# An LSTM step on Trainium2: gate tanh in the layout of the matmul, hidden state transposed at the end

## The chip, the cores and the metric

One core of a Trainium2 chip runs the whole kernel. The metric is the device time of one launch in microseconds (us). All data is fp32.

## What is computed

```
xz = x @ Wx + b                                  # x: 16 x 256 x 256 (batch, time, width)
for t in range(256):                             # one LSTM layer, 256 steps in sequence
    i, f, o, g = split(xz[:, t] + h @ Wh, 4)     # h: 16 x 256, starts as cond; c starts as 0
    c = sigmoid(f) * c + sigmoid(i) * tanh(g)
    h = sigmoid(o) * tanh(c);  hs[:, t] = h
x = x + hs
# adapter: rank-8 factors a1, b1, a2, b2 for each batch row, made from cond by layernorm and two layers
mid = gelu(x @ base_down + (x @ a2) @ b2^T)
x = x + mid @ base_up^T + (mid @ b1) @ a1^T
```

The 256 LSTM steps depend on one another: h of one step is an operand of the next step's matmuls. The adapter works on whole blocks of tokens and has no such chain.

## The kernel before

Time is cut into 32 blocks of 8 steps (`TB = 8`), 256 steps in all. Each engine has its own program, written out in order of execution, and the engines meet through semaphores. An engine never takes a later instruction before an earlier one, so a wait holds up all that stands behind it on the same engine.

One step goes as follows (sigmoids are computed as tanh, with factors of 2 folded into weights and scales). The 256 hidden units are split into two halves, m = 0 and m = 1, of 128 units, and a half into four groups of 32 units, which go to the four quadrants of 32 partitions.

- TensorE (lines 654 to 673): the stationary operand is h, 128 units by 16 batch rows, and the moving one a slice of `wh`. The result lies with the batch on partitions: in quadrant j, rows 32j to 32j+15 are the batch and the columns are gates by 32 units. `z_bank[0]` and `z_bank[1]` hold i, f and g of a half (96 columns) and `o_bank` holds gate o of both halves (64 columns). Each sum has two parts, kc = 0 (the first half of h) and kc = 1 (the second). `order` is the list of (kc, m), each pair being 8 matmuls as the chip runs them (4 quadrants in two passes). Behind these 48 matmuls, the step's share of other work follows on TensorE: projection of x for two blocks ahead (line 492), and pieces of the adapter of an earlier block (lines 503 to 549).
- VectorE (lines 810 to 871): `turn` transposes each 32x32 block of a z bank (96 columns), so that units lie on partitions and the 16 batch rows are columns. `turn_o` does the same for the 64 columns of gate o. Then `cell_products` (32 columns: both products of a half), `new_cell` (16 columns) and `new_hidden` (16 columns, straight into `h_t`, from which TensorE loads its weights). At the end of a step stands at most one larger operation of the other work.
- ScalarE (lines 403 to 454): `gates_of(m)` is tanh of 48 columns (3 gates by 16 batch rows), then `tanh_o` (32 columns), `tanh_cell(0)`, `seed_bank(0)`, `tanh_cell(1)`, `seed_bank(1)`, `seed_o`. A seed copies the next step's projection from SBUF into the PSUM bank (96 or 64 columns), onto which the matmuls accumulate. `tanc`, the tanh of the cell, lies in PSUM.
- GpSimd adds h to x once a block (`add_h`), and SyncE issues all DMAs.

At s = 0 of a block VectorE also waits for `xp_ready`, an addition of GpSimd two blocks back, ahead of the step's first operation. Lines 655 to 659 have the waits of TensorE for the two halves of h (`ht_ready`).

Of the kernel before, what the change touches and what calls it, by code (L numbers as in the profile page):

```python
# [20 lines left out]
ALU = mybir.AluOpType  # L21
ACT = mybir.ActivationFunctionType
AX = mybir.AxisListType

B, T, D, H = 16, 256, 256, 256
G = 4
P = 128
NQ, NM, C = 4, 2, 32
# [5 lines left out]
GC = 3 * C  # L34
OC = NM * C
# [19 lines left out]
def lstm_adapter(nc, x, cond, Wx, Wh, b, base_up, base_down, gamma, beta, W1, bias1, W2, bias2, out):  # L55
    ctx = ExitStack()
    with ctx:
        def sb(name, shape):
            return ctx.enter_context(nc.sbuf_tensor(name, shape, F32))

        def psum(name):
            return ctx.enter_context(nc.psum_tensor(name, [P, 512], F32))

        def sem(name):
            return ctx.enter_context(nc.semaphore(name))
# [45 lines left out]
        gates = [[sb(f"gates{i}_{m}", [P, 4 * B]) for m in range(NM)] for i in range(2)]  # L111
        gate_o = sb("gate_o", [P, NM * B])
        prod = [sb(f"prod{m}", [P, 2 * B]) for m in range(NM)]
# [16 lines left out]
        tanc_bank = psum("tanc")  # L130
        tanc = [tanc_bank[:, 0:B], o_bank[:, 2 * OC:2 * OC + B]]
        zt = [z_bank[m][:, GC:2 * GC] for m in range(NM)]
        zt_o = o_bank[:, OC:2 * OC]
# [33 lines left out]
        turned = [sem(f"turned{m}") for m in both]  # L167
        turned_o = sem("turned_o")
# [147 lines left out]
        def _(act):  # L316
# [82 lines left out]
            def one_block(k, front):  # L399
                a, e, done = follower(k), early(k), follower(k.plus(-1))  # L400
                for s in range(TB):
# [4 lines left out]
                    def gates_of(m):  # L406
                        act.wait_ge(turned[m], n)
                        act.activation(gates[s % 2][m][:, 0:3 * B].rearrange("p (g b) -> p g b", b=B),  # L408
                                       zt[m].rearrange("p (g c) -> p g c", c=C)[:, :, 0:B], ACT.Tanh,
                                       scale=0.25).then_inc(gates_ready[m], 1)  # L410

                    def tanh_o():
                        act.wait_ge(turned_o, n)
                        act.activation(gate_o[:, :].rearrange("p (m b) -> p m b", b=B),  # L414
                                       zt_o.rearrange("p (m c) -> p m c", c=C)[:, :, 0:B], ACT.Tanh,
                                       scale=0.25).then_inc(gate_o_ready, 1)

                    def tanh_cell(m):
                        act.wait_ge(cell_ready[m], n)
                        act.activation(tanc[m], gates[(s + 1) % 2][m][:, 3 * B:4 * B], ACT.Tanh,  # L420
                                       scale=0.5).then_inc(tanc_ready[m], 1)
# [3 lines left out]
                    tanh_o()  # L425
                    tanh_cell(0)
                    if more:
                        act.wait_ge(gates_ready[0], n)
                        seed_bank(ahead.par, s_next, 0)
                    tanh_cell(1)  # L430
                    if more:
                        act.wait_ge(gates_ready[1], n)
                        seed_bank(ahead.par, s_next, 1)
                        act.wait_ge(gate_o_ready, n)
                        act.wait_ge(ht_ready[1], n + 1)
                        seed_o(ahead.par, s_next)
# [28 lines left out]
        def _(pe):  # L465
# [173 lines left out]
            def one_block(k, front):  # L639
# [3 lines left out]
                for s in range(TB):  # L643
# [10 lines left out]
                    order = ((0, 0), (1, 0), (0, 1), (1, 1), (0, OG), (1, OG))  # L654
# [86 lines left out]
        def _(dve):  # L741
# [32 lines left out]
            for m in both:  # L774
                dve.memset(gates[0][m][:, 3 * B:4 * B], 0.0).then_inc(zeroed, 1)
# [34 lines left out]
            def turn(m, n):  # L810
                dve.wait_ge(z_ready[m], n)
                dve.transpose(zt[m], z_bank[m][:, 0:GC]).then_inc(turned[m], 1)  # L812

            def turn_o(n):
                dve.wait_ge(zo_ready, n)
                dve.transpose(zt_o, o_bank[:, 0:OC]).then_inc(turned_o, 1)  # L816

            def cell_products(s, m, n):

                now = gates[s % 2][m]  # L820
                dve.wait_ge(gates_ready[m], n)
                dve.scalar_tensor_tensor(prod[m][:, :], now[:, 0:2 * B], 1.0, now[:, 2 * B:4 * B],  # L822
                                         ALU.add, ALU.mult).then_inc(prod_ready[m], 1)

            def new_cell(s, m, n):
                dve.wait_ge(prod_ready[m], n)
                dve.scalar_tensor_tensor(gates[(s + 1) % 2][m][:, 3 * B:4 * B], prod[m][:, B:2 * B], 0.5,  # L827
                                         prod[m][:, 0:B], ALU.mult, ALU.add).then_inc(cell_ready[m], 1)

            def new_hidden(k, s, m, n):  # L830
                if m == 0:
                    dve.wait_ge(gate_o_ready, n)
                dve.wait_ge(tanc_ready[m], n)
                dve.scalar_tensor_tensor(h_t[k.par][:, m, s, 0:B], gate_o[:, B * m:B * (m + 1)], 1.0, tanc[m],  # L834
                                         ALU.add, ALU.mult).then_inc(ht_ready[m], 1)
# [19 lines left out]
            def one_block(k, front):  # L855
                a, e, f = follower(k), early(k), k.plus(2)
                for s in range(TB):
# [3 lines left out]
                    turn(0, n)  # L861
                    turn(1, n)
                    cell_products(s, 0, n)
                    turn_o(n)
# [3 lines left out]
                    new_hidden(k, s, 0, n)  # L868
                    if s == 7 and not front and k.p == 1:
                        mask_u(last_early)  # L870
                    new_hidden(k, s, 1, n)
# [89 lines left out]
```

## Time and profile before

| what | value |
|---|---|
| median of 3 runs | 625.43 us (625.42 to 625.47) |
| the profiled execution: time, span | 625.42 us, 623.4 us |
| TensorE matmul busy | 599.6 us (96%) |
| VectorE busy | 477.0 us (77%) |
| ScalarE busy | 386.4 us (62%) |
| GpSimd busy | 38.2 us (6%) |
| mean granted TensorE clock | 0.994 |

The span is from the first to the last instruction of the profiled execution; 2.0 us of its time lie outside it. PE is TensorE's matmuls, PEld its weight loads, DVE is VectorE, ACT ScalarE and POOL GpSimd. Busy shares overlap: engines work at the same time, and matmuls are recorded longer than the distance between them, since they are pipelined. A duration of a DVE or ACT instruction runs to the end of its write, and the next one can start before that.

### The profile page before, as it was taken

What the parts mean: (1) busy time and instruction counts of PE and PEld (TensorE: products, weight loads), DVE (VectorE), ACT (ScalarE), POOL (GpSimd) and SP (SyncE); (2) the same over time, 40 slices, a digit from 0 to 9 for tenths busy, and PEclk for the clock granted to TensorE, in tenths of its full rate; (3) what the DMA queues carried; (4) which work ended last, traced back from release to release, by engine and by line L of the source; (5) the groups of instructions that cost most, each with busy time, mean ns of one, the idle gap of its engine ahead of it and who ended that gap; (6) DMA issues with size and microseconds to landing.
All of it is one profiled execution on the core that took longest, in us unless ns stands there. A gap on an engine that the chain in (4) does not pass through costs nothing.

```text
span 623.4 us, 34579 instructions
## 1 busy us (share of the span) xinstructions
PE 599.6 (96%) x14176; PEld 452.4 (73%) x14176; DVE 477.0 (77%) x2548; ACT 386.4 (62%) x2158; POOL 38.2 (6%) x78
## 2 busy tenths in 40 slices
PE   8789999999999999999999999999999999999997
PEld 5555555777777777777777777777777777777886
DVE  3566666887888888788888878888888888888773
ACT  2355555666666666666666666666666666666662
POOL 3000000000000000000000000000000000000000
PEclk9799999999999999999999999999999999999999
DMA  4893630232222123232311232322123232311201
GB/s 159 230 217 140 179 45 13 37 46 54 55 54 40 26 46 54 55 54 54 51 30 31 55 53 56 54 53 38 30 47 54 55 54 54 50 31 22 55 20 35
DMA packets 31471, 38.74 MB, mean 62 GB/s; under 512 B 3601, under 2 KB 29505, under 8 KB 30290
## 3 DMA queue, kind: packets, MB, share of 16 engines
q1 hardware_dynamic: 31282, 36.51, 27.3%
q8 instruction: 112, 1.84, 1.4%
q14 instruction: 45, 0.37, 0.2%
q0 software_dynamic: 32, 0.03, 0.0%
HBM read 15.55 MB, written 4.19 MB: 32 GB/s over the span
## 4 chain that ended last, share of the span: by engine, by line
PE 84%; DVE 11%; issue 2%; DMA 1%; SPq 0%; ACT 0%; POOL 0%; DVEq 0%; POOLq 0%; ACTq 0%
PE z L670 35%; PE x_bank L492 19%; PE aux L518 8%; PE z_o L670 7%; PE out_bank L599 4%; PE aux L525 3%; DVE z L812 3%; PE aux L503 2%; DVE prod L822 2%; DVE gates L827 2%; PE out_bank L549 2%; DVE h_t L834 2%; DVE z_o L816 2%; PE out_bank L541 1%; PE x_bank L518 1%
## 5 line engine op out<-in xcount | busy, mean ns | idle before, releaser
L670 PEld LDWEIGHTS z<-wh,h_t 128*16 128x16 f32 x8160 | 156.6, 96 | 112.6 <-DVE h_t L834 93.1
L670 PE MATMUL z<-wh,h_t 128*16 128x96 f32 x8160 | 225.2, 248 | 13.3 <-DVE h_t L834 9.6
L812 DVE STREAM_TRANSPOSE z<-z 128x96 f32<-128x96 f32 x512 | 151.2, 298 | 92.0 <-PE z L670 68.5
L408 ACT ACTIVATE gates<-z 128x48 f32<-128x48 f32 x512 | 107.6, 210 | 145.7 <-DVE z L812 117.9
L492 PE MATMUL x_bank<-wx,x_t 128*128 128x256 f32 x512 | 150.2, 397 | 0.5 <-ACT x_t L326 0.5
L332 ACT ACTIVATE z<-seed 128x96 f32<-128x96 f32 x512 | 123.7, 242 | 5.6 <-DMA seed<-proj 5.6
L670 PE MATMUL z_o<-wh,h_t 128*16 128x64 f32 x4080 | 104.7, 219 | 0.3 <-issue 0.3
L822 DVE SCALAR_TENSOR_TENSOR prod<-gates 128x32 f32<-128x32 f32 x512 | 97.6, 191 | 0.8
L492 PEld LDWEIGHTS x_bank<-wx,x_t 128*128 128x128 f32 x512 | 85.9, 197 | 11.8 <-issue 1.5
L827 DVE SCALAR_TENSOR_TENSOR gates<-prod 128x16 f32<-128x16 f32 x512 | 84.2, 164 | 8.7
L670 PEld LDWEIGHTS z_o<-wh,h_t 128*16 128x16 f32 x4080 | 80.2, 97 | 0.6 <-issue 0.5
L336 ACT ACTIVATE z_o<-seed 128x64 f32<-128x64 f32 x256 | 58.3, 228 | 33.1 <-DVE h_t L834 1.5
L414 ACT ACTIVATE gate_o<-z_o 128x32 f32<-128x32 f32 x256 | 50.5, 197 | 29.3 <-DVE z_o L816 7.4
L816 DVE STREAM_TRANSPOSE z_o<-z_o 128x64 f32<-128x64 f32 x256 | 65.7, 257 | 0.4 <-PE z_o L670 0.3
L923 POOL TENSOR_TENSOR xp<-x_t,h_t 128x128 f32<-128x128 f32 x58 | 29.4, 527 | 496.8 <-DVE h_t L834 496.8
L747 DVE TENSOR_TENSOR proj<-x_bank,b_all 128x256 f32<-128x256 f32 x128 | 53.6, 418 | 5.4 <-PE x_bank L492 5.1
L834 DVE SCALAR_TENSOR_TENSOR h_t<-gate_o,tanc 128x16 f32<-128x16 f32 x256 | 43.8, 171 | 13.2 <-ACT tanc L420 0.8
L834 DVE SCALAR_TENSOR_TENSOR h_t<-gate_o,z_o 128x16 f32<-128x16 f32 x256 | 43.7, 171 | 8.9
L420 ACT ACTIVATE tanc<-gates 128x16 f32<-128x16 f32 x256 | 46.7, 182 | 0.0
L420 ACT ACTIVATE z_o<-gates 128x16 f32<-128x16 f32 x256 | 46.0, 180 | 0.1
L518 PE MATMUL aux<-xp,down 128*128 128x128 f32 x232 | 41.1, 300 | 0.0
L541 PE MATMUL out_bank<-act_t,up_t 128*128 128x128 f32 x232 | 36.0, 278 | 0.0
(109 smaller groups left out, 438.5 us busy)
## 6 DMA issues: line engine op xcount, KB each, us to landing
seed<-proj SPq DMA_DIRECT2D x128, 128.0 KB, 4.0
w<-in_L_cond_W SPq DMA_DIRECT2D x4, 2048.0 KB, 10.0
x_nat<-in_x SPq DMA_DIRECT2D x32, 128.0 KB, 4.0
out<-y_nat SPq DMA_DIRECT2D x32, 128.0 KB, 3.8
wx<-in_L_cond_Wx SPq DMA_DIRECT2D x2, 512.0 KB, 5.1
wh<-in_L_cond_Wh SPq DMA_DIRECT2D x2, 256.0 KB, 6.2
wh<-in_L_cond_Wh SPq DMA_DIRECT2D x1, 512.0 KB, 6.2
w<-in_L_cond_W SPq DMA_DIRECT2D x1, 256.0 KB, 4.3
```

The costliest lines, as they stand in the source:

```text
L332: act.activation(z_bank[m][:, 0:GC], seed[buf][:, s, GC * m:GC * (m + 1)], ACT.Copy)\
L336: act.activation(o_bank[:, 0:OC], seed[buf][:, s, NM * GC:ZW], ACT.Copy).then_inc(seeded_o, 1)
L408: act.activation(gates[s % 2][m][:, 0:3 * B].rearrange("p (g b) -> p g b", b=B), zt[m].rearrange("p (g c) -> p g c", c=C)[:, :, 0:B], ACT. ...
L420: act.activation(tanc[m], gates[(s + 1) % 2][m][:, 3 * B:4 * B], ACT.Tanh, scale=0.5).then_inc(tanc_ready[m], 1)
L492: ins = pe.matmul(x_bank[q % 2][:, 0:XW], x_t[f.k % N_X][:, kc, :], wx[:, kc, q * XW:(q + 1) * XW], start=(kc == 0), stop=(kc == 1))
L518: ins = pe.matmul(mid_bank[a.lane][:, cols], lhs, rhs, start=(part == 0), stop=(part == 2))
L670: ins = pe.matmul(dst, h_prev[:, kc, :], rhs, start=False, stop=(kc == 1), skip_group_check=True)
L812: dve.transpose(zt[m], z_bank[m][:, 0:GC]).then_inc(turned[m], 1)
L816: dve.transpose(zt_o, o_bank[:, 0:OC]).then_inc(turned_o, 1)
L822: dve.scalar_tensor_tensor(prod[m][:, :], now[:, 0:2 * B], 1.0, now[:, 2 * B:4 * B], ALU.add, ALU.mult).then_inc(prod_ready[m], 1)
L827: dve.scalar_tensor_tensor(gates[(s + 1) % 2][m][:, 3 * B:4 * B], prod[m][:, B:2 * B], 0.5, prod[m][:, 0:B], ALU.mult, ALU.add).then_inc(c ...
L834: dve.scalar_tensor_tensor(h_t[k.par][:, m, s, 0:B], gate_o[:, B * m:B * (m + 1)], 1.0, tanc[m], ALU.add, ALU.mult).then_inc(ht_ready[m], 1)
```

## The change

The transposes of the gates on VectorE are removed (three a step, 256 columns in all). tanh is taken of the matmul's result as it lies in PSUM: 96 columns for each half, 32 for gate o of each half, in two instructions where there was one. The cell, its products and tanh of the cell stay in this layout, with 32 unit columns where there were 16 batch columns (the 16 unused rows of each quadrant hold no batch). `new_hidden` writes `hid`, and a new transpose of 32 columns for each half writes `h_t`. `tanc` moves from PSUM to SBUF. `order` on TensorE changes: the two kc = 0 parts come first, then the two kc = 1 parts. `seed_o` no longer waits for `ht_ready[1]`. On ScalarE the order is gates 0, gates 1, o 0, tanh of cell 0, o 1, seed 0, tanh of cell 1, seed 1, seed o; on VectorE it is products 0, cell 0, products 1, cell 1, hidden 0, transpose 0, hidden 1, transpose 1.

```diff
@@ -108,9 +108,11 @@
 
         h_first = sb("h_first", [P, NM, B])
 
-        gates = [[sb(f"gates{i}_{m}", [P, 4 * B]) for m in range(NM)] for i in range(2)]
-        gate_o = sb("gate_o", [P, NM * B])
-        prod = [sb(f"prod{m}", [P, 2 * B]) for m in range(NM)]
+        gates = [[sb(f"gates{i}_{m}", [P, GC + C]) for m in range(NM)] for i in range(2)]
+        gate_o = sb("gate_o", [P, OC])
+        prod = [sb(f"prod{m}", [P, 2 * C]) for m in range(NM)]
+        tanc = [sb(f"tanc{m}", [P, C]) for m in range(NM)]
+        hid = [sb(f"hid{m}", [P, C]) for m in range(NM)]
         h_t = [sb(f"h_t{i}", [P, NM, TB, 32]) for i in range(2)]
 
         xp = [sb(f"xp{i}", [P, NM, P]) for i in range(2)]
@@ -127,10 +129,6 @@
         aux = psum("aux")
         out_bank = psum("out_bank")
         x_bank = [psum(f"x_bank{i}") for i in range(2)]
-        tanc_bank = psum("tanc")
-        tanc = [tanc_bank[:, 0:B], o_bank[:, 2 * OC:2 * OC + B]]
-        zt = [z_bank[m][:, GC:2 * GC] for m in range(NM)]
-        zt_o = o_bank[:, OC:2 * OC]
         mid_bank, up_bank = (aux, x_bank[0]), (out_bank, x_bank[1])
 
 
@@ -164,8 +162,7 @@
         prod_ready = [sem(f"prod_ready{m}") for m in both]
         cell_ready = [sem(f"cell_ready{m}") for m in both]
         tanc_ready = [sem(f"tanc_ready{m}") for m in both]
-        turned = [sem(f"turned{m}") for m in both]
-        turned_o = sem("turned_o")
+        hid_ready = [sem(f"hid_ready{m}") for m in both]
         ht_ready = [sem(f"ht_ready{m}") for m in both]
         xp_ready = sem("xp_ready")
         u_psum, u_ready = ([sem(f"{n}{i}") for i in lanes] for n in ("u_psum", "u_ready"))
@@ -404,26 +401,26 @@
                     ahead, s_next = (k, s + 1) if s < TB - 1 else (k.plus(1), 0)
 
                     def gates_of(m):
-                        act.wait_ge(turned[m], n)
-                        act.activation(gates[s % 2][m][:, 0:3 * B].rearrange("p (g b) -> p g b", b=B),
-                                       zt[m].rearrange("p (g c) -> p g c", c=C)[:, :, 0:B], ACT.Tanh,
+                        act.wait_ge(z_ready[m], n)
+                        act.activation(gates[s % 2][m][:, 0:GC], z_bank[m][:, 0:GC], ACT.Tanh,
                                        scale=0.25).then_inc(gates_ready[m], 1)
 
-                    def tanh_o():
-                        act.wait_ge(turned_o, n)
-                        act.activation(gate_o[:, :].rearrange("p (m b) -> p m b", b=B),
-                                       zt_o.rearrange("p (m c) -> p m c", c=C)[:, :, 0:B], ACT.Tanh,
-                                       scale=0.25).then_inc(gate_o_ready, 1)
+                    def tanh_o(m):
+
+                        cols = slice(C * m, C * (m + 1))
+                        return act.activation(gate_o[:, cols], o_bank[:, cols], ACT.Tanh, scale=0.25)
 
                     def tanh_cell(m):
                         act.wait_ge(cell_ready[m], n)
-                        act.activation(tanc[m], gates[(s + 1) % 2][m][:, 3 * B:4 * B], ACT.Tanh,
+                        act.activation(tanc[m][:, :], gates[(s + 1) % 2][m][:, GC:GC + C], ACT.Tanh,
                                        scale=0.5).then_inc(tanc_ready[m], 1)
 
                     gates_of(0)
                     gates_of(1)
-                    tanh_o()
+                    act.wait_ge(zo_ready, n)
+                    tanh_o(0)
                     tanh_cell(0)
+                    tanh_o(1).then_inc(gate_o_ready, 1)
                     if more:
                         act.wait_ge(gates_ready[0], n)
                         seed_bank(ahead.par, s_next, 0)
@@ -432,7 +429,6 @@
                         act.wait_ge(gates_ready[1], n)
                         seed_bank(ahead.par, s_next, 1)
                         act.wait_ge(gate_o_ready, n)
-                        act.wait_ge(ht_ready[1], n + 1)
                         seed_o(ahead.par, s_next)
 
                     if s == TB - 2 and (front or k.p == 0):
@@ -651,7 +647,7 @@
 
 
 
-                    order = ((0, 0), (1, 0), (0, 1), (1, 1), (0, OG), (1, OG))
+                    order = ((0, 0), (0, 1), (1, 0), (1, 1), (0, OG), (1, OG))
                     for i, (kc, m) in enumerate(order):
                         if kc not in [other[0] for other in order[:i]]:
                             pe.wait_ge(ht_ready[kc], n)
@@ -772,7 +768,7 @@
             dve.memset(zeros[:, :], 0.0).then_inc(zeroed, 1)
             dve.memset(hid_win[:, :, :], 0.0).then_inc(zeroed, 1)
             for m in both:
-                dve.memset(gates[0][m][:, 3 * B:4 * B], 0.0).then_inc(zeroed, 1)
+                dve.memset(gates[0][m][:, GC:GC + C], 0.0).then_inc(zeroed, 1)
 
             dve.wait_ge(b_psum, 1)
             dve.tensor_scalar(b_all[:, 0:2 * H], out_bank[:, :], 2.0, None, ALU.mult).then_inc(b_ready, 1)
@@ -807,32 +803,26 @@
             dve.wait_ge(consts_made, 2)
             dve.reduce_sum(own_row[:, :], ident[:, :].rearrange("p (r b) -> p b r", b=B), AX.X).then_inc(zeroed, 1)
 
-            def turn(m, n):
-                dve.wait_ge(z_ready[m], n)
-                dve.transpose(zt[m], z_bank[m][:, 0:GC]).then_inc(turned[m], 1)
-
-            def turn_o(n):
-                dve.wait_ge(zo_ready, n)
-                dve.transpose(zt_o, o_bank[:, 0:OC]).then_inc(turned_o, 1)
-
             def cell_products(s, m, n):
 
                 now = gates[s % 2][m]
                 dve.wait_ge(gates_ready[m], n)
-                dve.scalar_tensor_tensor(prod[m][:, :], now[:, 0:2 * B], 1.0, now[:, 2 * B:4 * B],
+                dve.scalar_tensor_tensor(prod[m][:, :], now[:, 0:2 * C], 1.0, now[:, 2 * C:4 * C],
                                          ALU.add, ALU.mult).then_inc(prod_ready[m], 1)
 
             def new_cell(s, m, n):
                 dve.wait_ge(prod_ready[m], n)
-                dve.scalar_tensor_tensor(gates[(s + 1) % 2][m][:, 3 * B:4 * B], prod[m][:, B:2 * B], 0.5,
-                                         prod[m][:, 0:B], ALU.mult, ALU.add).then_inc(cell_ready[m], 1)
-
-            def new_hidden(k, s, m, n):
-                if m == 0:
-                    dve.wait_ge(gate_o_ready, n)
+                dve.scalar_tensor_tensor(gates[(s + 1) % 2][m][:, GC:GC + C], prod[m][:, C:2 * C], 0.5,
+                                         prod[m][:, 0:C], ALU.mult, ALU.add).then_inc(cell_ready[m], 1)
+
+            def new_hidden(s, m, n):
                 dve.wait_ge(tanc_ready[m], n)
-                dve.scalar_tensor_tensor(h_t[k.par][:, m, s, 0:B], gate_o[:, B * m:B * (m + 1)], 1.0, tanc[m],
-                                         ALU.add, ALU.mult).then_inc(ht_ready[m], 1)
+                dve.scalar_tensor_tensor(hid[m][:, :], gate_o[:, C * m:C * (m + 1)], 1.0, tanc[m][:, :],
+                                         ALU.add, ALU.mult).then_inc(hid_ready[m], 1)
+
+            def transpose_hidden(k, s, m, n):
+                dve.wait_ge(hid_ready[m], n)
+                dve.transpose(h_t[k.par][:, m, s, :], hid[m][:, :]).then_inc(ht_ready[m], 1)
 
             def make_weights(k, s):
 
@@ -858,17 +848,16 @@
                     n = k.k * TB + (s + 1)
                     if s == 0 and k.at_least(2):
                         dve.wait_ge(xp_ready, k.k * 2 - 2)
-                    turn(0, n)
-                    turn(1, n)
                     cell_products(s, 0, n)
-                    turn_o(n)
                     new_cell(s, 0, n)
                     cell_products(s, 1, n)
                     new_cell(s, 1, n)
-                    new_hidden(k, s, 0, n)
+                    new_hidden(s, 0, n)
+                    transpose_hidden(k, s, 0, n)
                     if s == 7 and not front and k.p == 1:
                         mask_u(last_early)
-                    new_hidden(k, s, 1, n)
+                    new_hidden(s, 1, n)
+                    transpose_hidden(k, s, 1, n)
 
                     if s == 0 and a:
                         mask_u(a)
```

## Rows read from the trace of the kernel before

**Rows 1.** The page: busy times, and the chain that ended last by engine.

```profile
PE 599.6 (96%) x14176; PEld 452.4 (73%) x14176; DVE 477.0 (77%) x2548; ACT 386.4 (62%) x2158; POOL 38.2 (6%) x78
...
PE 84%; DVE 11%; issue 2%; DMA 1%; SPq 0%; ACT 0%; POOL 0%; DVEq 0%; POOLq 0%; ACTq 0%
```

**Rows 2.** Chain of waits in one step: start us, us, what.

```profile
408.97 0.94 PE z L670 x32
...
409.93 0.30 DVE z L812
```

**Rows 3.** Timeline of DVE, the next step: start us, us, instruction, [idle before].

```profile
411.15 0.17 DVE L834 SCALAR_TENSOR_TENSOR h_t<-gate_o,z_o 128x16 f32<-128x16 f32 x1
...
411.81 0.63 DVE L812 STREAM_TRANSPOSE z<-z 128x96 f32<-128x96 f32 x2 [0.15 <-PE z L670]
412.38 0.19 DVE L822 SCALAR_TENSOR_TENSOR prod<-gates 128x32 f32<-128x32 f32 x1
412.49 0.26 DVE L816 STREAM_TRANSPOSE z_o<-z_o 128x64 f32<-128x64 f32 x1
412.65 0.15 DVE L827 SCALAR_TENSOR_TENSOR gates<-prod 128x16 f32<-128x16 f32 x1
412.71 0.19 DVE L822 SCALAR_TENSOR_TENSOR prod<-gates 128x32 f32<-128x32 f32 x1
412.94 0.17 DVE L827 SCALAR_TENSOR_TENSOR gates<-prod 128x16 f32<-128x16 f32 x1
...
413.36 0.17 DVE L834 SCALAR_TENSOR_TENSOR h_t<-gate_o,z_o 128x16 f32<-128x16 f32 x1
```

**Rows 4.** Timeline of ACT in the same step.

```profile
412.14 0.54 ACT L408 ACTIVATE gates<-z 128x48 f32<-128x48 f32 x2 [0.19 <-DVE z L812]
412.78 0.20 ACT L414 ACTIVATE gate_o<-z_o 128x32 f32<-128x32 f32 x1
412.87 0.18 ACT L420 ACTIVATE tanc<-gates 128x16 f32<-128x16 f32 x1
412.98 0.25 ACT L332 ACTIVATE z<-seed 128x96 f32<-128x96 f32 x1
413.15 0.18 ACT L420 ACTIVATE z_o<-gates 128x16 f32<-128x16 f32 x1
```

**Rows 5.** Timeline of DVE: the halves of h in later steps.

```profile
415.64 0.17 DVE L834 SCALAR_TENSOR_TENSOR h_t<-gate_o,z_o 128x16 f32<-128x16 f32 x1
...
419.86 0.17 DVE L834 SCALAR_TENSOR_TENSOR h_t<-gate_o,tanc 128x16 f32<-128x16 f32 x1
420.06 0.17 DVE L834 SCALAR_TENSOR_TENSOR h_t<-gate_o,z_o 128x16 f32<-128x16 f32 x1
...
422.37 0.17 DVE L834 SCALAR_TENSOR_TENSOR h_t<-gate_o,z_o 128x16 f32<-128x16 f32 x1
...
424.68 0.17 DVE L834 SCALAR_TENSOR_TENSOR h_t<-gate_o,z_o 128x16 f32<-128x16 f32 x1
...
431.31 0.17 DVE L834 SCALAR_TENSOR_TENSOR h_t<-gate_o,z_o 128x16 f32<-128x16 f32 x1
```

**Rows 6.** Timeline of PEld: first weight load of a later step.

```profile
420.22 0.62 PEld L670 LDWEIGHTS z<-wh,h_t 128*16 128x16 f32 x32 [0.33 <-DVE h_t L834]
```

**Rows 7.** Waits, 106.6 to 612 us: who for whom, us, times, longest.

```profile
PEld z L670 <- DVE h_t L834: 78.7, 215, 0.9
```

**Rows 8.** Groups of instructions by shape: busy us, mean ns of one.

```profile
L812 DVE STREAM_TRANSPOSE z<-z 128x96 f32<-128x96 f32 x512 | 151.2, 298 | 92.0 <-PE z L670 68.5 <-POOL xp L923 6.8 <-POOL xp_early L923 0.7
...
L816 DVE STREAM_TRANSPOSE z_o<-z_o 128x64 f32<-128x64 f32 x256 | 65.7, 257 | 0.4 <-PE z_o L670 0.3
...
L326 ACT ACTIVATE x_t<-aux 128x256 f32<-128x256 f32 x32 | 11.8, 368 | 7.5 <-PE aux L470 7.4 <-issue 0.2
...
L753 DVE TENSOR_TENSOR v_own<-aux,own_row 128x128 f32<-128x128 f32 x29 | 8.2, 283 | 1.6 <-PE aux L525 1.6
...
L385 ACT ACTIVATE wx<-wx 128x512 f32<-128x512 f32 x1 | 0.6, 630 | 3.5 <-DMA wx<-in_L_cond_Wx 3.5
```


## The prediction

> **What bounds the kernel now.** I read the page first. TensorE is busy 96% and the chain that ended last is 84% PE [rows 1], which looks like a kernel bound by TensorE. The chain of waits, read in order of time, says otherwise for most steps: after the step's z matmuls it leaves TensorE for VectorE, and TensorE's 0.94 us there are wide because matmuls overlap and wait [rows 2]. So I went to the timelines of one step. The second half of h is written at 411.15 and again at 413.36: a step of 2.21 us [rows 3]. Adding its links: h ends at 411.32; the first transpose starts at 411.81, 0.49 later, and the second starts 0.33 after it (two take 0.63, one 0.30); the second tanh starts 0.33 after the second transpose and ends at 412.68 [rows 3, 4]; products at 412.71, cell at 412.94, tanh of cell at 413.15, h at 413.36 [rows 3, 4]. Each link starts 0.03 to 0.04 us after the end of the one before. It is a pure chain through half m = 1. ScalarE is level with it: o at 412.78, tanh of cell 0 at 412.87, the seed at 412.98, tanh of cell 1 at 413.15, thus gaps of 0.09, 0.11 and 0.17 between starts, where cell 1 ended at 413.11 [rows 3, 4].
>
> The starts of the second half of h over a block of eight steps give 2.28 (413.36 to 415.64), then 2.21 twice (to 420.06), 2.31 (422.37), 2.31 (424.68), and three of 2.21 (431.31): 17.95 us [rows 3, 5]. The two of 2.31 are where TensorE's other work is longest: the first weight load stands at 420.22, although half 0 of h, started at 419.86, was ready at 420.03 [rows 5, 6]. There TensorE exceeds the chain by 0.10 only. The 0.07 extra of the first step goes with the additional wait on GpSimd's addition. TensorE waits for h 215 times after 106.6 us [rows 7], in nearly all of the 28 blocks from there on. So the latency of one step decides, and TensorE has at most 0.1 us a step in reserve above it.
>
> **The change, part by part.** I count from the end of the second half of h (0) to the end of the next.
>
> Matmuls. Each (kc, m) pair is 8 matmuls, two of them being 0.33 us (the distance of the two transposes), so 0.165 each. Once the second half of h is there, only (1, 0) lies ahead of z0, as before, so z0 is readable at 0.49. z1 then needs one pair more, not two: 0.66 instead of 0.82. The price is that both kc = 0 pairs (0.33) must run before the second half comes; it now comes later behind the first (below), so this costs nothing. TensorE's work in a step is unchanged.
>
> tanh of gates, 96 columns from PSUM. 48 columns take 0.21 (0.54 for two that start 0.33 apart) and 256 take 0.368 [rows 4, 8], bounds 0.21 and 0.37; some 0.8 ns a column over 48 more gives 0.25. Gates 0 end at 0.74, gates 1 at 0.91.
>
> Products, 64 columns: 32 take 0.19, 128 of a tensor operation 0.283 [rows 3, 8], about 1.04 ns a column, so 0.225 (0.19 to 0.28). Products 0 start at 0.77; the new cell 0 follows at 1.03 (32 columns: 0.19 like the products of 32 now, 0.15 to 0.19). Here the halves collide. Products 1 could start at 0.94, but stand in VectorE's queue behind cell 0, which waits for products 0 until 1.03. Before, z1 came 0.33 after z0 and the halves interleaved; now the distance is 0.165 and a half needs 0.26 for its products. With an issue gap of 0.08 (0.06 for 16 columns, rows 3) products 1 start near 1.12 and cell 1 ends near 1.56. The order edit thus buys 0.165 on z1 and this queue takes it back.
>
> ScalarE. tanh of cell 0 starts at 1.25. Behind it now stand tanh o 1 (new there), the seed of bank 0, and then tanh of cell 1. Gaps by rows 4: 0.12 for 32 columns from SBUF (0.11 for 16), 0.09 for o, 0.17 for the seed. So tanh of cell 1 starts at 1.63, not at the 1.59 that cell 1 allows. The new wait for `zo_ready` ahead of o 0 costs nothing: z_o is complete 0.25 after z1 (two pairs of 64 columns), near 0.9, and what queues behind it is tanh of cell 0 at 1.25. Were that cover gone, each 0.1 us would be 0.1 a step.
>
> tanh of cell 1, 32 columns, SBUF to SBUF. 16 columns into PSUM take 0.18 [rows 4]; 512 columns from SBUF to SBUF take 0.63 [rows 8], less 512 x 0.83 ns leaves 0.20. I take 0.22 (0.195 to 0.24), end 1.85.
>
> Hidden 1, 32 columns: 0.19 (0.17 to 0.19), start 1.885, end 2.075. Transpose 1, 32 columns in SBUF, is a form the trace lacks. In PSUM 96 columns take 0.298 and 64 take 0.257 [rows 8]; the same slope gives 0.215. Bounds: 0.15 (the shortest DVE operation of rows 3) and 0.257. I take 0.215: it starts at 2.11 and ends at 2.325. The period is 2.325 against 2.21, +0.115. Alone, the length of the chain would have fallen: transpose of 96 out (-0.33 with its hop), z1 earlier (-0.165), transpose of 32 in (+0.25), wider operations (+0.15), about -0.10. The collisions on VectorE (+0.17) and ScalarE (+0.05) turn it round.
>
> Half 0: tanh of cell 0 ends at 1.47, hidden 0 at 1.69, its transpose at 1.94; with 0.05 and the two kc = 0 pairs TensorE is ready for kc = 1 at 2.32, ahead of 2.38 when half 1 allows it. Nothing lost there.
>
> The `seed_o` wait removed: the 64-column seed and the larger ScalarE operations after it move ahead of h 1; they were not on the chain and are not now. Evacuations, masks and residuals on VectorE stand behind transpose 1 and have 0.77 us before products 0 (0.49 before): cheaper cover than now. GpSimd's addition starts with the first half of h, as before. No DMA moves.
>
> **The sum.** Seven steps of 2.325 (the 2.31 of TensorE's two is now under the chain) and the first with its additional wait 2.385 make 18.66 us a block against 17.95: +0.71, times 28 blocks = +19.9. In the first four blocks TensorE is longer in most steps; I count the 7 steps of the first and 8 more at +0.115: +1.7. The profiled time of 625.42 us (its span of 623.4 and 2.0 outside it), which equals the median, becomes 647.0.
>
> One rule of the Trainium skill speaks for a smaller loss. "VectorE: DVE Perf Modes", section "The TRN2 errata", gives VectorE 58 cycles of fixed cost with SBUF sources and 120 with PSUM, 65 ns apart at 0.96 GHz; an estimate by that rule puts the transpose at 0.15 and the period at 2.26. The rows disagree: h with a PSUM operand takes 0.17 and the cell of the same 16 columns from SBUF 0.15 to 0.17, so I do not use it in the sum.
>
> **Rivals.**
> (a) Operations in SBUF are cheap: gates 0.245, transpose 0.17, tanh of cell 0.195. The period is 2.25, the block 5 x 2.25 + 2 x 2.31 + 2.31 = 18.18, +0.23, and with 28 blocks and +0.6 for the start 632.5 us. For it: no transposes in SBUF are in the trace. Against: ScalarE's SBUF row is dear.
> (b) Faster: the halves do not collide, because ScalarE and VectorE find gaps that I don't see (products 1 start at 0.94 rather than 1.12). Then half 1 needs 2.21 - 0.10 = 2.11; five steps gain 0.10 while the TensorE-bound three stay: -0.5 a block, 611 us. It decides where products 1 would get in ahead of cell 0; the written order puts them behind it.
> (c) TensorE hides it: a 96% busy engine sets the pace and the time stays at 625.4. For it rows 1; against it rows 2 and 7.
> (d) The unseen prices are at their upper ends (transpose 0.255, tanh of cell 0.235, larger gaps): period 2.40, block 7 x 2.40 + 2.46 = 19.26, +1.31, 664 us with the start.
>
> **How the numbers follow.** The forecast has 0.62, (a) 0.17, (b) 0.08, (c) 0.04, (d) 0.09. The forecast's own range is 640 to 655. The range reaches into (a) and part way to (d): 629 to 658. What can be told from no change in this kernel is 0.2%, 1.3 us: faster 0.09, within it 0.04, slower 0.87.
>
> **What would show it.** In the profile after: h transposes 2.3 us apart in the steps that now take 2.21; products 1 starting about 0.09 behind cell 0 and not 0.03 behind the end of gates 1; tanh of cell 1 starting 0.17 behind the seed; the transpose of 32 columns near 0.215; z1's tanh 0.165 behind z0's. VectorE's busy time falls (two transposes of 64 columns together for three of 256) though the time grows. It is wrong if the steps stay at 2.21 or less, or if products 1 follow gates 1 directly.

## The result and the profile after

The changed kernel takes 646.62 us (median of 4 runs, 644.83 to 648.85) where the kernel before takes 625.45 (4 runs, 625.42 to 628.63): a ratio of 1.033, with a 95% interval of 1.030 to 1.036. The forecast was 647.0. The profiled execution took 645.61 us, with a span of 643.6; all 21 executions of the changed kernel on record lie between 644.83 and 649.39 us.

The page of the changed kernel: busy times, the chain that ended last by engine, and its main groups (busy us, mean ns of one, idle before).

```profile
PE 604.5 (94%) x14176; PEld 450.4 (70%) x14176; DVE 430.3 (67%) x2292; ACT 412.8 (64%) x2414; POOL 38.2 (6%) x78
...
PE 63%; DVE 25%; ACT 6%; issue 4%; DMA 1%; SPq 0%; ACTq 0%; DVEq 0%
...
L810 DVE SCALAR_TENSOR_TENSOR prod<-gates 128x64 f32<-128x64 f32 x512 | 113.2, 221 | 155.5 <-ACT gates L405 140.7
L405 ACT ACTIVATE gates<-z 128x96 f32<-128x96 f32 x512 | 106.2, 250 | 149.9 <-PE z L666 149.5
...
L415 ACT ACTIVATE tanc<-gates 128x32 f32<-128x32 f32 x512 | 114.5, 224 | 48.1 <-DVE gates L815 47.8
...
L825 DVE STREAM_TRANSPOSE h_t<-hid 128x32 f32<-128x32 f32 x512 | 108.4, 212 | 17.4
L815 DVE SCALAR_TENSOR_TENSOR gates<-prod 128x32 f32<-128x32 f32 x512 | 98.1, 192 | 17.5
...
L820 DVE SCALAR_TENSOR_TENSOR hid<-gate_o,tanc 128x32 f32<-128x32 f32 x512 | 98.3, 192 | 1.2 <-ACT tanc L415 1.2
```

VectorE's busy time fell by 47 us (477.0 to 430.3) and the kernel became 20 us longer. The 47 us are not all work removed: where operations overlap, busy time counts them once. The durations of VectorE's instructions, added up one by one, fell by 77 us (578.4 to 501.4), and in the first experiment below, which removes nothing from VectorE, its busy time falls to 453.3 all the same. In the chain that ended last, PE's share fell from 84% [rows 1] to 63% and DVE and ACT took 31%: more of the time is the step's own latency.

One step on VectorE, as in [rows 3] (start us, us, instruction).

```profile
421.66 0.21 DVE L825 STREAM_TRANSPOSE h_t<-hid 128x32 f32<-128x32 f32 x1
...
422.63 0.23 DVE L810 SCALAR_TENSOR_TENSOR prod<-gates 128x64 f32<-128x64 f32 x1 [0.46 <-ACT gates L405]
422.90 0.19 DVE L815 SCALAR_TENSOR_TENSOR gates<-prod 128x32 f32<-128x32 f32 x1
423.00 0.22 DVE L810 SCALAR_TENSOR_TENSOR prod<-gates 128x64 f32<-128x64 f32 x1
423.26 0.19 DVE L815 SCALAR_TENSOR_TENSOR gates<-prod 128x32 f32<-128x32 f32 x1
...
423.61 0.21 DVE L825 STREAM_TRANSPOSE h_t<-hid 128x32 f32<-128x32 f32 x1
423.75 0.19 DVE L820 SCALAR_TENSOR_TENSOR hid<-gate_o,tanc 128x32 f32<-128x32 f32 x1
423.98 0.21 DVE L825 STREAM_TRANSPOSE h_t<-hid 128x32 f32<-128x32 f32 x1
```

The same step on ScalarE, as in [rows 4].

```profile
422.35 0.41 ACT L405 ACTIVATE gates<-z 128x96 f32<-128x96 f32 x2 [0.66 <-PE z L666]
...
423.12 0.23 ACT L415 ACTIVATE tanc<-gates 128x32 f32<-128x32 f32 x1 [0.18 <-DVE gates L815]
423.26 0.18 ACT L411 ACTIVATE gate_o<-z_o 128x32 f32<-128x32 f32 x1
423.33 0.25 ACT L329 ACTIVATE z<-seed 128x96 f32<-128x96 f32 x1
423.51 0.22 ACT L415 ACTIVATE tanc<-gates 128x32 f32<-128x32 f32 x1
```

The second half of h is written at 421.66 and again at 423.98: 2.32 us a step for 2.21. On VectorE the operations of the two halves stand one directly behind the other: products 0 (422.63), cell 0, products 1, cell 1. Gates 0 and 1 together take 0.41, so the second starts 0.16 after the first; but the second products start at 423.00, 0.10 behind cell 0 and 0.37 behind the first products. From there on half 1 stays 0.36 to 0.39 behind half 0, up to the two transposes (423.61 and 423.98). On ScalarE, o 1 and the seed lie between the two tanhs of the cell; the second starts at 423.51, 0.18 behind the seed's 423.33, while cell 1 had ended at 423.45, 0.06 before. Other hops from cell to tanh take 0.03 to 0.04.

Second half of h over a block of eight steps, as in [rows 5] (428.69 less 426.30 is the block's first step).

```profile
426.30 0.21 DVE L825 STREAM_TRANSPOSE h_t<-hid 128x32 f32<-128x32 f32 x1
...
428.69 0.21 DVE L825 STREAM_TRANSPOSE h_t<-hid 128x32 f32<-128x32 f32 x1
...
444.95 0.21 DVE L825 STREAM_TRANSPOSE h_t<-hid 128x32 f32<-128x32 f32 x1
```

The eight steps take 18.65 us (426.30 to 444.95) against 17.95: 2.39 for the first, 2.32 for all the others. The two steps a block that TensorE's other work had held at 2.31 are 2.32 like the rest.

Waits from 106.6 us to the last step, as in [rows 7].

```profile
PEld z L666 <- DVE h_t L825: 94.1, 214, 1.0
```

TensorE's idle time before z rose from 78.7 to 94.1 us.

### The profile page after: what moved, and what is told of

Read it like the earlier page. It is cut to its first block, busy times and chain, and to the rows that moved or that the text cites. A ratio compares the mean times of both kernels' runs of the same rounds, so it can differ in the third digit from the quotient of the medians.

```text
span 643.6 us, 34068 instructions
## 1 busy us (share of the span) xinstructions
PE 604.5 (94%) x14176; PEld 450.4 (70%) x14176; DVE 430.3 (67%) x2292; ACT 412.8 (64%) x2414; POOL 38.2 (6%) x78
## 4 chain that ended last, share of the span: by engine, by line
PE 63%; DVE 25%; ACT 6%; issue 4%; DMA 1%; SPq 0%; ACTq 0%; DVEq 0%
PE z L666 31%; PE x_bank L488 9%; DVE gates L815 8%; DVE prod L810 8%; PE aux L514 8%; ACT gates L405 6%; DVE h_t L825 5%; PE z_o L666 4%; PE out_bank L595 4%; DVE hid L820 3%; PE aux L499 2%; PE out_bank L545 1%; PE out_bank L537 1%; DMA seed<-proj 1%; PE x_bank L514 1%
## 5 line engine op out<-in xcount | busy, mean ns | idle before, releaser
L810 DVE SCALAR_TENSOR_TENSOR prod<-gates 128x64 f32<-128x64 f32 x512 | 113.2, 221 | 155.5 <-ACT gates L405 140.7
L405 ACT ACTIVATE gates<-z 128x96 f32<-128x96 f32 x512 | 106.2, 250 | 149.9 <-PE z L666 149.5
L415 ACT ACTIVATE tanc<-gates 128x32 f32<-128x32 f32 x512 | 114.5, 224 | 48.1 <-DVE gates L815 47.8
L825 DVE STREAM_TRANSPOSE h_t<-hid 128x32 f32<-128x32 f32 x512 | 108.4, 212 | 17.4
L815 DVE SCALAR_TENSOR_TENSOR gates<-prod 128x32 f32<-128x32 f32 x512 | 98.1, 192 | 17.5
L820 DVE SCALAR_TENSOR_TENSOR hid<-gate_o,tanc 128x32 f32<-128x32 f32 x512 | 98.3, 192 | 1.2 <-ACT tanc L415 1.2
L411 ACT ACTIVATE gate_o<-z_o 128x32 f32<-128x32 f32 x512 | 96.1, 188 | 2.4 <-PE z_o L666 2.4
L514 PEld LDWEIGHTS aux<-xp,down 128*128 128x128 f32 x232 | 30.2, 190 | 6.0 <-issue 0.2
L537 PEld LDWEIGHTS out_bank<-act_t,up_t 128*128 128x128 f32 x232 | 33.3, 204 | 0.6
L514 PE MATMUL aux<-u_own,b_t 128*128 128x128 f32 x116 | 22.6, 275 | 0.6 <-issue 0.5
```

The lines of the kernel that those rows point to most:

```text
L405: act.activation(gates[s % 2][m][:, 0:GC], z_bank[m][:, 0:GC], ACT.Tanh, scale=0.25).then_inc(gates_ready[m], 1)
L411: return act.activation(gate_o[:, cols], o_bank[:, cols], ACT.Tanh, scale=0.25)
L415: act.activation(tanc[m][:, :], gates[(s + 1) % 2][m][:, GC:GC + C], ACT.Tanh, scale=0.5).then_inc(tanc_ready[m], 1)
L514: ins = pe.matmul(mid_bank[a.lane][:, cols], lhs, rhs, start=(part == 0), stop=(part == 2))
L537: ins = pe.matmul(up_bank[a.lane][:, cols], lhs, rhs, start=(part == 0), stop=(part == 2))
L810: dve.scalar_tensor_tensor(prod[m][:, :], now[:, 0:2 * C], 1.0, now[:, 2 * C:4 * C], ALU.add, ALU.mult).then_inc(prod_ready[m], 1)
```

## The experiments

A step's length below is the distance between two writes of the second half of h outside the first step of a block. Its median over the 28 blocks behind the fourth is good to 0.01 us; single steps are longer. The ratios are to the kernel before as it ran beside each experiment: a median of 625.85 us over 7 runs for the first, second, third and fifth experiments, and of 627.13 over 17 for the four others. The diffs are shortened: `..` stands for arguments, and lines that only follow from the edit are left out.

Kernels with the same step differ by up to 6 us in time. In the profile after, the 28 blocks take 3.4 us more than 28 median blocks would (2.8 in the profile of before), and only 0.7 to 1.0 in the second, third and fourth experiments. Much of it is rare gaps in which TensorE waits for nothing that the profile shows. Behind the fourth block there is one of 1.4 us in the profile after, one of 0.5 in that of before, one of 1.1 with tanh of o 1 moved, two of 1.4 and 1.2 with tanh of the cell in PSUM, and none above 0.2 in the second, third and fourth experiments. Why one kernel has more of them than another stays open. The first four blocks and the first step of a block differ too: in the third experiment they are shorter by some 1.3 and 0.9 us in all. So the step's length tells what an edit did to the chain, and the time tells it only to some microseconds.

**The order of the matmuls alone, in the old layout**

```diff
-order = ((0, 0), (1, 0), (0, 1), (1, 1), (0, OG), (1, OG))
+order = ((0, 0), (0, 1), (1, 0), (1, 1), (0, OG), (1, OG))
```

> The kernel before with one edit of the change alone, the matmul order (0,0), (0,1), (1,0), (1,1). My theory: kc = 1 cannot start until both kc = 0 pairs have run, 0.33 us behind the first half of h, and in the old layout the first half of h comes only 0.205 us ahead of the second. So the step is set by half 0: 1.95 us from the first kc = 1 matmul to the write of half 0, plus 0.05 and 0.33, 2.33 us a step for 2.21. That is about 18.7 us a block and 648 us in all, with h_t 2.33 apart and no idle TensorE time between the kc = 0 and kc = 1 pairs. Rival A (the order is free, as the prediction had it for the new layout): 2.21 a step, 625 us. Rival B (z1 comes 0.165 us earlier and the chain of half 1 follows): down to 2.05 in the five steps that TensorE does not bind, about 605 us.

649.35 us (648.06 to 650.42), ratio 1.037 (1.035 to 1.039). Timeline of all engines, lines of one step.

```profile
430.34 0.17 DVE L834 SCALAR_TENSOR_TENSOR h_t<-gate_o,z_o 128x16 f32<-128x16 f32 x1
...
432.48 0.17 DVE L834 SCALAR_TENSOR_TENSOR h_t<-gate_o,tanc 128x16 f32<-128x16 f32 x1
...
432.68 0.17 DVE L834 SCALAR_TENSOR_TENSOR h_t<-gate_o,z_o 128x16 f32<-128x16 f32 x1
432.70 0.63 PEld L670 LDWEIGHTS z<-wh,h_t 128*16 128x16 f32 x32 [0.60 <-DVE h_t L834]
...
433.46 0.46 DVE L812 STREAM_TRANSPOSE z<-z 128x96 f32<-128x96 f32 x2 [0.28 <-PE z L670]
```

The step is 2.34 (430.34 to 432.68). Half 0 of h ends at 432.65 (432.48 plus 0.17) and TensorE begins at 432.70. The first transpose of z starts 0.76 after that, at 433.46; in the kernel before it starts 0.49 after the end of half 1 [rows 3]. z1 does come closer behind z0 (two transposes in 0.46 where they took 0.63), to no use. One edit of one line, which takes no work away and adds none, costs as much as the whole change: 23.5 us against the 625.85 that the kernel before took beside it.

**The new layout with the old order of the matmuls**

```diff
-order = ((0, 0), (0, 1), (1, 0), (1, 1), (0, OG), (1, OG))
+order = ((0, 0), (1, 0), (0, 1), (1, 1), (0, OG), (1, OG))
```

> The changed kernel with the matmul order of before, (0,0), (1,0), (0,1), (1,1). My theory: z1 then comes 0.165 us later, but the products of half 1 stood that long in VectorE's queue behind cell 0 anyway (they could start at 0.94 us behind h and started at 1.13), so they start at the same time and the step stays 2.32 us: 646 us. The wait of the products of half 1 turns from cell 0 to the tanh. Rival A (the order edit had bought its 0.165 us in this layout): 2.32 + 0.165 = 2.48 us a step, about 680 us. Rival B (the close spacing of the halves is what makes them collide, and the old spacing of 0.33 us lets them interleave without loss): 2.21 us or less, 625 us.

642.93 us (641.26 to 643.91), ratio 1.027 (1.024 to 1.030). Timelines of VectorE and of ScalarE.

```profile
430.57 0.21 DVE L825 STREAM_TRANSPOSE h_t<-hid 128x32 f32<-128x32 f32 x1
...
432.90 0.21 DVE L825 STREAM_TRANSPOSE h_t<-hid 128x32 f32<-128x32 f32 x1
...
433.87 0.23 DVE L810 SCALAR_TENSOR_TENSOR prod<-gates 128x64 f32<-128x64 f32 x1 [0.46 <-ACT gates L405]
434.13 0.19 DVE L815 SCALAR_TENSOR_TENSOR gates<-prod 128x32 f32<-128x32 f32 x1
434.24 0.22 DVE L810 SCALAR_TENSOR_TENSOR prod<-gates 128x64 f32<-128x64 f32 x1
```

```profile
433.59 0.58 ACT L405 ACTIVATE gates<-z 128x96 f32<-128x96 f32 x2 [0.36 <-PE z L666]
```

The tanhs of the gates take 0.58 together, so they stand 0.33 apart again, and gates 1 end at 434.17. The second products still start at 434.24, 0.11 behind cell 0 and 0.07 behind the end of gates 1, where a hop takes 0.03 to 0.04: VectorE's queue still decides, now by some 0.03 only. The step is 2.33 here (430.57 to 432.90) and 2.32 in the median over the blocks: unchanged, as my theory had it, and neither 2.48 nor 2.21. The time came out 3 us under the 646 of my theory, with a step of the length that it gave; TensorE's unexplained gaps are next to absent from this profile.

**Both queues lifted**

```diff
 # VectorE
 cell_products(s, 0, n)
-new_cell(s, 0, n)
 cell_products(s, 1, n)
+new_cell(s, 0, n)
 new_cell(s, 1, n)
 new_hidden(s, 0, n)
-transpose_hidden(k, s, 0, n)
 new_hidden(s, 1, n)
+transpose_hidden(k, s, 0, n)
 transpose_hidden(k, s, 1, n)
 # ScalarE
 tanh_o(0)
+tanh_o(1)
 tanh_cell(0)
-tanh_o(1)
-seed_bank(.., 0)
 tanh_cell(1)
+seed_bank(.., 0)
 seed_bank(.., 1)
```

> The changed kernel with both queues of the prediction lifted: on VectorE products 0, products 1, cell 0, cell 1, hidden 0, hidden 1, transpose 0, transpose 1; on ScalarE gates 0, gates 1, o 0, o 1, tanh of cell 0, tanh of cell 1, and then the seeds. My theory: the second half of h is then written 2.13 us after the last one, but the first half only at 1.99, 0.14 ahead of it, and both kc = 0 pairs (0.33 us) must still run ahead of kc = 1: 1.99 + 0.05 + 0.33 gives a step of 2.31 to 2.32 us, 645 us, no gain, with the wait moved to TensorE. In the profile TensorE starts at the first half of h and the kc = 1 loads no longer wait for the second. Rival (the two queues are all that costs): 2.13 to 2.15 us in the steps that TensorE's work does not bind and 2.28 to 2.31 in the three others, 17.6 us a block, 616 us.

641.73 us (640.01 to 643.16), ratio 1.025 (1.022 to 1.028). Timelines of VectorE and of the weight loads.

```profile
431.00 0.33 DVE L824 STREAM_TRANSPOSE h_t<-hid 128x32 f32<-128x32 f32 x2
...
432.30 0.39 DVE L809 SCALAR_TENSOR_TENSOR prod<-gates 128x64 f32<-128x64 f32 x2 [0.66 <-ACT gates L405]
432.61 0.31 DVE L814 SCALAR_TENSOR_TENSOR gates<-prod 128x32 f32<-128x32 f32 x2
...
433.32 0.33 DVE L824 STREAM_TRANSPOSE h_t<-hid 128x32 f32<-128x32 f32 x2
```

```profile
433.58 0.63 PEld L665 LDWEIGHTS z<-wh,h_t 128*16 128x16 f32 x32 [0.57 <-DVE h_t L824]
```

The step is still 2.32 (431.00 to 433.32), though half 1 no longer waits in either queue: the two cells start within 0.31 less 0.19, some 0.12 us of each other, and the two transposes take 0.33 together. Half 0 ends at 433.53, 433.32 plus its 0.21, and TensorE starts at 433.58; it then runs its 0.33 us of kc = 0 pairs, until 433.91, while half 1 has been there since 433.65. The rival of 616 us is out; the time is 3 us under the 645 of my theory, the step is the one it gave. The bound is now half 0, by way of TensorE's kc = 0 pairs.

VectorE's queue has not gone altogether, though; it has changed sides. Products 1 now stand ahead of cell 0, which starts 0.31 behind products 0 (432.30 to 432.61), where in the changed kernel it starts 0.27 behind (422.63 to 422.90). Without these 0.04 half 0 would allow a step of some 2.28, an estimate. The changed kernel's profile gives the same: half 0 ends at 423.82, and with 0.05 and 0.33 TensorE is ready for kc = 1 at 424.20, 0.04 ahead of the 424.24 that half 1 allows.

**Both queues lifted and the old order**

```diff
 (the kernel above)
-order = ((0, 0), (0, 1), (1, 0), (1, 1), (0, OG), (1, OG))
+order = ((0, 0), (1, 0), (0, 1), (1, 1), (0, OG), (1, OG))
```

> The changed kernel with both queues lifted as in the third experiment and the matmul order of before besides. My theory: z1 comes 0.165 us later again, products 1 start at 1.09 us, cell 0 queues behind them to 1.23, and the halves then stand at 2.15 and 2.29; the first half plus 0.05 and one kc = 0 pair of 0.165 gives 2.31 to 2.32 us a step: 641 to 645 us. So no arrangement of the two halves in this layout reaches the 2.21 of the kernel before. Rival (the kc = 0 pairs of the new matmul order were the only thing in the way once the queues are lifted): 2.15 us a step, TensorE-bound in three steps, 616 us.

640.8 us (639.69 to 641.69), ratio 1.022 (1.019 to 1.026). Timelines of VectorE and of the weight loads.

```profile
430.95 0.33 DVE L824 STREAM_TRANSPOSE h_t<-hid 128x32 f32<-128x32 f32 x2
...
432.08 0.55 DVE L809 SCALAR_TENSOR_TENSOR prod<-gates 128x64 f32<-128x64 f32 x2 [0.50 <-ACT gates L405]
432.55 0.31 DVE L814 SCALAR_TENSOR_TENSOR gates<-prod 128x32 f32<-128x32 f32 x2
...
433.26 0.33 DVE L824 STREAM_TRANSPOSE h_t<-hid 128x32 f32<-128x32 f32 x2
```

```profile
433.53 0.62 PEld L665 LDWEIGHTS z<-wh,h_t 128*16 128x16 f32 x32 [0.57 <-DVE h_t L824]
```

The step is 2.31 from 430.95 to 433.26, 2.32 in the median, as my theory had it; the time is just under its 641 to 645 us. The products now take 0.55 for two: the second wait for the tanh of the late z1, and cell 0 stands behind them, 0.47 after the first products (432.08 to 432.55) where 0.27 would do. The changed kernel and these two variants are three arrangements of the same operations with three different waits and one length. Cell 0 loses time behind products 1 in both variants, so they do not show what the layout would allow with no queue at all; my theory's word that no arrangement reaches 2.21 is borne out only for those tried.

**tanh of o 1 out of ScalarE's queue**

```diff
 tanh_o(0)
+tanh_o(1)
 tanh_cell(0)
-tanh_o(1)
 seed_bank(.., 0)
 tanh_cell(1)
```

> The changed kernel with tanh of o 1 ahead of tanh of cell 0 on ScalarE, where ScalarE is idle (from 0.99 to 1.25 us behind h). It takes 0.08 to 0.12 us out of the queue in front of tanh of cell 1. My theory: tanh of cell 1 then starts when cell 1 is there, which is only 0.02 us earlier than the queue allowed, so the step goes from 2.32 to 2.30 us and the time to 642 us. Rival (ScalarE's queue has the size that the prediction gave it, 0.05 us): 2.275 us and 636 us. Rival (VectorE alone sets the step): 2.32 and 646 us.

643.05 us (642.36 to 643.55), ratio 1.027 (1.025 to 1.029). Timelines of VectorE and of ScalarE.

```profile
430.24 0.21 DVE L825 STREAM_TRANSPOSE h_t<-hid 128x32 f32<-128x32 f32 x1
...
431.83 0.19 DVE L815 SCALAR_TENSOR_TENSOR gates<-prod 128x32 f32<-128x32 f32 x1
...
432.54 0.21 DVE L825 STREAM_TRANSPOSE h_t<-hid 128x32 f32<-128x32 f32 x1
```

```profile
431.83 0.24 ACT L329 ACTIVATE z<-seed 128x96 f32<-128x96 f32 x1
432.06 0.23 ACT L415 ACTIVATE tanc<-gates 128x32 f32<-128x32 f32 x1
```

The second tanh of the cell starts at 432.06, 0.23 behind the seed: it waits for cell 1, which ran from 431.83 to 432.02, and no longer for ScalarE. The step is 2.30 here (430.24 to 432.54; 2.31 in the median). ScalarE's queue was worth 0.01 to 0.02 us a step, not the 0.05 of the prediction. The time, 642 us expected, tells less than the step does.

**tanh of the cell back in PSUM**

```diff
-tanc = [sb(f"tanc{m}", [P, C]) for m in range(NM)]
+tanc_bank = psum("tanc")
+tanc = [tanc_bank[:, 0:C], o_bank[:, OC:OC + C]]
 act.wait_ge(gate_o_ready, n)
+act.wait_ge(hid_ready[1], n)
 seed_o(ahead.par, s_next)
```

> The changed kernel with tanh of the cell back in PSUM (half 0 in a bank of its own, half 1 in the bank of gate o, whose seed then waits for hidden 1). My theory: ScalarE's write to PSUM is some 0.025 to 0.03 us shorter than to SBUF (0.18 for 16 columns before, and 13 ns for 16 more, against the 0.22 measured in the changed kernel), and tanh of cell 1 is on the chain, so the step goes from 2.32 to about 2.295 us and the time falls by 5 to 6 us against the changed kernel, to about 640 us. Rival (the destination costs nothing, the width does): tanh of the cell stays at 0.22 and the step at 2.32.

641.71 us (640.93 to 641.93), ratio 1.023 (1.020 to 1.026). Groups of instructions (busy us, mean ns of one), and the second half of h on VectorE in two steps that follow each other.

```profile
L416 ACT ACTIVATE tanc<-gates 128x32 f32<-128x32 f32 x256 | 51.4, 201 | 48.0 <-DVE gates L817 48.0
...
L416 ACT ACTIVATE z_o<-gates 128x32 f32<-128x32 f32 x256 | 48.8, 191 | 0.0
```

```profile
425.65 0.21 DVE L827 STREAM_TRANSPOSE h_t<-hid 128x32 f32<-128x32 f32 x1
...
427.94 0.21 DVE L827 STREAM_TRANSPOSE h_t<-hid 128x32 f32<-128x32 f32 x1
```

tanh of the cell takes 0.201 and 0.191 us with its result in PSUM, and took 0.224 in SBUF on average. The half that is on the chain (written beside gate o) gains 0.03, and the step falls from 2.32 to 2.29. So this edit of the change, one of several, was 0.03 of its 0.11. Two steps a block stay at 2.31, the length at which TensorE's other work held them in the kernel before [rows 5].

**The hidden state in PSUM ahead of its transpose**

```diff
-hid = [sb(f"hid{m}", [P, C]) for m in range(NM)]
+hid_bank = psum("hid")
+hid = [hid_bank[:, C * m:C * (m + 1)] for m in range(NM)]
```

> The changed kernel with the hidden state ahead of its transpose in PSUM (a bank of its own) rather than in SBUF: hidden 0 and 1 write PSUM, the transposes read it. My theory: VectorE's fixed cost does not depend much on the memory of its operands: the transpose stays near 0.21 and hidden near 0.19, the step at 2.32 us and the time within 2 us of the changed kernel. Rival (the rule of 62 cycles more with a PSUM source in the Trainium skill, VectorE: DVE Perf Modes, The TRN2 errata): the transpose goes to 0.28 us, the step to 2.385 and the time to 660 us.

647.3 us (645.84 to 648.8), ratio 1.033 (1.029 to 1.036). Groups of instructions, as above.

```profile
L826 DVE STREAM_TRANSPOSE h_t<-hid 128x32 f32<-128x32 f32 x512 | 110.7, 216 | 17.6
...
L821 DVE SCALAR_TENSOR_TENSOR hid<-gate_o,tanc 128x32 f32<-128x32 f32 x512 | 102.5, 200 | 0.1
```

The transpose takes 216 ns from PSUM and 212 from SBUF, hidden 200 into PSUM and 192 into SBUF, and the median step is 2.33: the 12 ns of the two. The Trainium skill's table of fixed costs ("VectorE: DVE Perf Modes", "The TRN2 errata") gives VectorE 58 cycles with an SBUF source and 120 with PSUM, by estimate 65 ns apart at its 0.96 GHz. That distance is not there for this transpose of 32 columns; the order of the two is, by 4 ns. The measurement decides.

**The old layout with the seed ahead of tanh o**

```diff
+seed_bank(.., 0)
 tanh_o()
 tanh_cell(0)
-seed_bank(.., 0)
 tanh_cell(1)
```

> The kernel before with the seed of bank 0 moved on ScalarE from between the two tanhs of the cell to the idle time ahead of tanh o. Before, tanh of cell 1 started exactly 0.17 us behind the seed, 6 ns later than cell 1 allowed. My theory: those 6 ns a step are all there is, 0 to 1.3 us in all, 624 to 625 us; tanh of cell 0 and half 0 of h come 0.025 us later, which TensorE's 0.04 us of reserve hides. Rival (ScalarE's queue holds more of the chain than that, 0.03 us or more a step): 618 us or less. Rival (the later half 0 is not hidden): 0.02 us more a step, 629 us.

624.33 us (622.26 to 625.0, 12 runs), ratio 0.995 (0.994 to 0.997) to 17 runs of the kernel before on the same chip, whose median was 627.13 there. Second halves of h on VectorE, and the group of tanh of cell 1.

```profile
410.46 0.17 DVE L834 SCALAR_TENSOR_TENSOR h_t<-gate_o,z_o 128x16 f32<-128x16 f32 x1
...
412.68 0.17 DVE L834 SCALAR_TENSOR_TENSOR h_t<-gate_o,z_o 128x16 f32<-128x16 f32 x1
```

```profile
L420 ACT ACTIVATE z_o<-gates 128x16 f32<-128x16 f32 x256 | 47.9, 187 | 22.5
```

The steps did not become shorter: 2.22 from 410.46 to 412.68 (2.21 to 2.22 in the median where TensorE's other work does not hold them), and the median block takes 17.97 us against 17.95. tanh of cell 1 takes 187 ns where it took 180 by the page of before, which eats the 6 ns it starts earlier. The 0.5% in the timing is clear of its interval, but the profiles do not show where it comes from; the kernel before varied from 624.8 to 630.3 in these runs. The time lies within the 624 to 625 us of my theory, but its reason is not borne out. No other variant beat the kernel before.

## Why the prediction was right, and which of its steps were not

- *The latency of half 1 bounds a step, TensorE has 0.1 us in reserve.* Held: the step grew by what the chain grew, and the steps of 2.31 that TensorE bound are 2.32 like the others.
- *Prices of forms not in the trace.* Gates of 96 columns 0.25 (measured 0.250), products of 64 0.225 (0.221), cell of 32 0.19 (0.192), tanh of the cell 0.22 (0.224), hidden 0.19 (0.192), transpose of 32 columns in SBUF 0.215 (0.212). Each was taken from the nearest rows, some by slope; none is off by more than 5 ns. For the products the prediction writes 1.04 ns a column, where its two rows (0.19 for 32 columns, 0.283 for 128) give 0.97, hence 0.221, which is what was measured. The period of 2.325 was measured as 2.32.
- *The halves collide on VectorE.* Held: the second products start 0.10 behind cell 0. With the old order of the matmuls z1 came 0.165 later, and the step stayed at 2.32, which is the strongest sign of the queue.
- *They collide on ScalarE, +0.05.* The mechanism held, its size was too large: 0.01 to 0.02 by the experiment. The tanh of cell 1 was put at 1.63 behind h and started at 1.64 (421.87 to 423.51), but cell 1 ended later than forecast: 1.58 behind h (423.45) and not 1.56, as the issue gap behind cell 0 had been taken as 0.08 and was 0.10. With a hop of 0.04, as measured where o 1 was moved, cell 1 allowed 1.62 and not 1.59, and less was left for ScalarE to add.
- *The kc = 0 pairs cost nothing.* Right for the changed kernel, where the halves of h come 0.37 apart, and only there. In the old layout the same edit costs 0.13 a step, and once half 1 is out of the queues the two pairs, behind half 0, set the step. Even in the changed kernel they are only 0.04 short of it.
- *Rival (b), 611 us if the halves do not collide.* Its size was wrong. I had followed half 1 alone to 2.11 and not half 0 through TensorE. With half 1 out of the queues the step is 2.32. The collision is what bounds the changed kernel, but taking it away gives nothing back by itself: half 0 by way of TensorE comes next, at 2.28 by the estimate above and at 2.32 with the queue that the new order makes, and TensorE's own work holds two steps a block at 2.31. In the arrangements tried the step lies between 2.29 and 2.33.
- *The sum.* 28 blocks of +0.71 were forecast as +19.9. The second half of h went from 106.63 at the end of the fourth block to its last write 525.4 us later, where it took 505.3: +20.1. Of this, 28 times 0.70 (18.65 less 17.95) are 19.6, and some 0.5 are the difference between steps that stand out of the pattern in the two profiles. So +19.9 was right in its mechanism, and some tenths of its closeness are luck.
- *The first four blocks, +1.7.* Mis-sized. The end of the fourth block's second half was 106.61 before (106.44 plus 0.17) and is 106.84 after (106.63 plus 0.21): +0.2. From its first step to its last, the first block grew by 0.6, where 0.8 was counted. The second block became 0.55 shorter, mostly because a gap of TensorE near 43 us, in which it waits for nothing that the profile shows, was 1.9 us before and 1.3 after. The third and fourth took the same to 0.01 us, so the eight chain-bound steps counted there were not found.
- *The total.* The sum starts from a profiled execution, and by that measure the forecast of 647.0 met 645.61: 1.4 too much, about what the start had been given too much. That the median, 646.62, lies only 0.4 from the forecast is luck.

## What to carry to other kernels

Where a recurrence runs in two interleaved halves over in-order engines, work out both halves to the next step's first instruction and take the larger; the length of one half's chain says little, since ScalarE's queue, TensorE's own work and the other half lay within 0.05 us of it here. Removing busy time from an engine (47 us of VectorE) bought nothing, and making matmuls wait behind others that they do not need cost 23.5 us by itself. An order in which the engines' queues fit is a property of the durations: when widths change, recompute every start on every queue.

## What the hardware showed

- ScalarE's write to PSUM is shorter than to SBUF: 191 to 201 ns for 32 columns against 224 (tanh of the cell, read from SBUF both times). VectorE's is longer by 8 ns (200 against 192, `hid`).
- A transpose of 32 columns by 128 partitions takes 212 ns (from SBUF), of 64 columns 257 and of 96 columns 298 (both in PSUM) [rows 8]. Two of 32 columns right behind each other take 0.33 us, more than one of 96.
- The second operation of a queue can start well ahead of the end of the first: 0.10 us between the starts of cell 0 and the second products, each some 0.2 long.
